# x + beta and the last x(D+1) on GpSimd leave the loop of a state-space and mixture-of-experts kernel

### Which function is being tuned?

```python
def attn(x, A, B, C, D, gamma, beta):          # x: 2 x 2048 x 256
    xB = einsum('bsd,nd->bsn', x, B)
    state = tanh(state @ A.T + xB[t])          # scan over time, 128 states
    y = states @ C.T + D * x + x
    return layernorm(y) * gamma + beta

def ffn(x2, ...):                              # 8 experts, 2 of one half chosen per token
    comb = weights of the two chosen experts   # sigmoid of x2 @ router_weight.T
    routed = sum_e comb[e] * ((silu(x2 @ w_gate[e]) * (x2 @ w_up[e])) @ w_down[e])
    shared = (silu(x2 @ sw_gate) * (x2 @ sw_up)) @ sw_down
    return routed + shared

x  = layernorm(x + attn(x, ...))               # x2 below
x  = layernorm(x + ffn(x, ...))
```

### What was edited?

GpSimd's x + beta of groups 2 and 3 follows that of groups 0 and 1, ahead of group 0's inverse deviations. x + beta of groups 4 and 5 and x(D+1) of group 6 follow those deviations. Group 7's x(D+1) and group 6's x + beta stay in group 0's experts, and group 7's x + beta goes into group 1's. In the scan, C's second products for group 0 move from steps 10 and 11 to 13 and 14, x2's transpositions from 26 to 29 to 27 to 30, and the router's products from steps 30 and 31 to behind step 31. The arithmetic is the same.

```diff
-        PE_AT = {1: (0, 0), 2: (0, 1), 10: (1, 0), 11: (1, 1), 26: (4, 0), 27: (4, 1), 28: (5, 0), 29: (5, 1),
-                 30: (6, 0), 31: (6, 1)}
-        ACT_AT = {27: 5, 29: 6, 31: 7}
+        PE_AT = {1: (0, 0), 2: (0, 1), 13: (1, 0), 14: (1, 1), 27: (4, 0), 28: (4, 1), 29: (5, 0), 30: (5, 1)}
+        ACT_AT = {28: 5, 30: 6, 31: 7}
...
                 if i in PE_AT:
                     e, half = PE_AT[i]
                     piece(e, 0, 0, main, halves=(half,))
+                if i == L - 1:
+                    piece(6, 0, 0, main)
...
-            for n in range(AHEAD):
+            for n in range(AHEAD + 2):
                 pool.wait_ge(xT_turned, T4 * (n + 1))
                 residual(n * T4, T4)
...
             pool.wait_ge(xT_turned, L)
+            for n in range(AHEAD + 2, SKIPPED):
+                residual(n * T4, T4)
+            skip(SKIPPED * T4, T4)
             pool.wait_ge(met_known, 1)
...
-            def group(g, par, first=False, final=False, prepare=True):
+            def group(g, par, first=False, second=False, final=False):
...
                     low(g, e, (par + e) % 2)
-                    if isinstance(g, int) and g < G - SKIPPED and e < T4:
-                        skip((g + SKIPPED) * T4 + e, 1)
-                    elif prepare and T4 <= e < 2 * T4:
-                        residual((g + AHEAD) * T4 + e % T4, 1)
+                    if first and e < T4:
+                        skip((SKIPPED + 1) * T4 + e, 1)
+                    elif first and e < 2 * T4:
+                        residual(SKIPPED * T4 + e % T4, 1)
+                    elif second and T4 <= e < 2 * T4:
+                        residual((SKIPPED + 1) * T4 + e % T4, 1)
...
             group(0, 0, first=True)
-            group(1, 1)
             pool.wait_ge(skip_done, L)
+            group(1, 1, second=True)
             with pool.Fori(1, G // 2 - 1) as two:
                 group(two * 2, 0)
                 group(two * 2 + 1, 1)
-            group(G - 2, 0, prepare=False)
-            group(G - 1, 1, final=True, prepare=False)
+            group(G - 2, 0)
+            group(G - 1, 1, final=True)
```

### What does the profiler show before the change?

One profiled execution on the slowest core, in us unless ns is written; L12 is line 12 of the kernel. 1 busy time (PEld: TensorE's weight loads), 2 busy tenths in 40 slices (PEclk: granted clock), 3 DMA queues, 4 the chain that ended last, 5 costly groups with the idle time before them and its releaser, 6 DMA issues.

```text
span 411.3 us, 7492 instructions
## 1 busy us (share of the span) xinstructions
PE 375.7 (91%) x2563; PEld 247.0 (60%) x2563; DVE 320.3 (78%) x744; ACT 136.7 (33%) x276; POOL 161.4 (39%) x173
## 2 busy tenths in 40 slices
PE   6999998797999989998999899989998999999991
PEld 5889987353666555655565556555654565555561
DVE  2359972679679997899789978997899889974564
ACT  2554233222442243223332333233333333333330
POOL 1863020145434643354235522552256225423232
PEclk9999999999999999999999999999999999999998
DMA  6990000061009110911092007201620152007211
GB/s 209 307 309 2 2 1 2 4 162 44 0 29 160 21 53 17 166 27 41 14 165 40 22 33 162 42 5 47 149 55 0 53 145 62 22 33 163 43 53 51
DMA packets 15902, 29.96 MB, mean 73 GB/s; under 512 B 1720, under 2 KB 4288, under 8 KB 15872
## 3 DMA queue, kind: packets, MB, share of 16 engines
q1 hardware_dynamic: 15872, 29.58, 28.7%
HBM read 25.24 MB, written 4.33 MB: 72 GB/s over the span
## 4 chain that ended last, share of the span: by engine, by line
issue 30%; PE 21%; DVE 20%; POOL 13%; DMA 7%; SPq 5%; ACT 3%; POOLq 1%; DVEq 0%; ACTq 0%
PE bank L385 7%; POOL h L980 7%; PE bank L298 4%; DMA xT<-comb_dram 3%; PE bank L304 3%; PE bank L455 3%; SPq L211 3%; POOL rstd L964 3%; POOL xres L945 3%; DVE xT L854 3%; DVE st L699 3%; DVE xT L858 2%; DMA xres<-in_L_attn_x_dram 2%; DVE wu L732 2%; DMA comb_dram<-combT 1%
## 5 line engine op out<-in xcount | busy, mean ns | idle before, releaser
L980 POOL TENSOR_TENSOR h<-xT,h 128x512 f16<-128x512 f32 x72 | 85.9, 1194 | 191.6 <-ACT h L582 191.6
L455 PE MATMUL bank<-wd,h 128*128 128x256 f16 x864 | 106.1, 273 | 1.5 <-POOL h L980 0.6
L385 PE MATMUL bank<-x2T,wu 128*128 128x512 f16 x432 | 105.9, 381 | 0.0
L385 PE MATMUL bank<-x2T,wg 128*128 128x512 f16 x432 | 105.8, 381 | 0.0
L455 PEld LDWEIGHTS bank<-wd,h 128*128 128x128 f16 x864 | 83.9, 98 | 26.4 <-issue 2.3
L582 ACT ACTIVATE h<-xT 128x512 f16<-128x512 f32 x72 | 45.3, 630 | 141.1 <-DVE xT L858 137.7
L385 PEld LDWEIGHTS bank<-x2T,wu 128*128 128x128 f16 x432 | 42.6, 99 | 51.9 <-issue 1.7
L854 DVE SCALAR_TENSOR_TENSOR xT<-bank,u_un,xT 128x512 f32<-128x512 f32 x64 | 47.5, 743 | 23.2 <-ACT xT L571 22.3
L385 PEld LDWEIGHTS bank<-x2T,wg 128*128 128x128 f16 x432 | 41.7, 98 | 36.1 <-issue 0.5
L571 ACT ACTIVATE xT<-bank,g_un 128x512 f32<-128x512 f32 x72 | 49.1, 682 | 40.8 <-PE bank L385 33.0
L858 DVE TENSOR_TENSOR xT<-xT 128x512 f32<-128x512 f32 x64 | 44.7, 698 | 8.6 <-DMA xT<-comb_dram 6.7
(11 more groups left out here) (122 smaller groups left out, 336.1 us busy)
## 6 DMA issues: line engine op xcount, KB each, us to landing
xT<-comb_dram SPq DMA_DIRECT2D x64, 256.0 KB, 7.3
xres<-in_L_attn_x_dram SPq DMA_DIRECT2D x7, 512.0 KB, 5.9
out_dram<-xskip SPq DMA_DIRECT2D x7, 512.0 KB, 2.6
wd<-in_L_ffn_w_down_dram SPq DMA_DIRECT2D x1, 1024.0 KB, 6.9
xres<-in_L_attn_x_dram SPq DMA_DIRECT2D x2, 256.0 KB, 3.1
out_dram<-xskip SPq DMA_DIRECT2D x2, 256.0 KB, 2.0
B_sb<-in_L_attn_B_dram SPq DMA_DIRECT2D x1, 128.0 KB, 2.3
C_sb<-in_L_attn_C_dram SPq DMA_DIRECT2D x1, 128.0 KB
```

Source lines behind the costliest of these rows:

```text
L385: last = pe.matmul(ps[:, :], w[:, pw, e, m // 3, :], x2T[:, par, px, m // 3, :], start=(m == 0), stop=(m == NUP // 2 - 1))
L455: return pe.matmul(ps_y[t // 2][:, (t % 2) * DM:(t % 2 + 1) * DM], h16[:, e % 3, ph, t * P:(t + 1) * P], wd16[:, pw, e, :], start=start, s ...
L980: nc.gpsimd.tensor_tensor(h16[:, e % 3, 1, :], h[:, b, :], h16[:, e % 3, 0, :], ALU.subtract).then_inc(h_low, 1)
```

### How fast was the old version?

| | before |
|---|---|
| median of 3 runs | 412.2 us |
| the profiled execution's own time | 413.04 us |
| its span in the trace | 411.3 us |
| TensorE busy (matmul) | 375.7 us, 91% |
| VectorE busy | 320.3 us, 78% |
| ScalarE busy | 136.7 us, 33% |
| GpSimd busy | 161.4 us, 39% |
| GpSimd x + beta (L945) | 26 operations, 22.6 us |
| GpSimd x(D+1) (L940) | 14 operations, 20.6 us |
| mean granted TensorE clock | 0.992 |

### What happened to the run time?

New time over old: 0.9966, so close to no change.

The changed kernel took 411.12 us (median of 20 runs, 409.34 to 413.16) against 412.27 us for the kernel before in the same series. The ratio is 0.9966, with a 95% interval of 0.9951 to 0.9981: 1.4 us faster by the ratio, 1.2 by the medians. A second series on one chip, ten runs of the changed kernel and 19 of the kernel before, gave 411.56 against 412.75 us, ratio 0.9971 (0.9952 to 0.9991). In each series one slow execution of the kernel before (647.0 and 646.4 us) is left out of the ratio.

A forecast was written before the change was run, and what follows sets the result against it. In the loop TensorE sets the pace, busy 39.06 of group 5's 41.50 us, otherwise waiting for VectorE, which GpSimd delays. Sum: 412.2 - 6.7 (loop gain) + 4.5 (scan cost) = 410.0 us, range 406.2 to 412.4.

The forecast's parts named there:

- the two large terms: The loop's gain, 6.7 us with group 1 included, and the cost in the scan before group 0, taken as 4.5 us.
- VectorE waits for the running GpSimd operation: On SBUF, a VectorE operation waits until the running GpSimd operation ends; one slips in between two.
- Gain per group of the loop: Groups 2 to 5 lose their x + beta on GpSimd: 1.6 us less each, 6.4 us together.
- Group 1 without x(D+1): Group 1 loses only its x(D+1) on GpSimd: a gain of 0.3 us, as a guess.
- Lag where VectorE splits the weights into pairs of fp16 numbers: Stage of the splits: VectorE gets only gaps, falls behind 2.4 to 4.7 us; C's later second products absorb about 2.6.
- Loss at x2: End of the scan: three GpSimd operations of 2.34 us; x2's last tile some 6 us after the deviation, not 1.4.
- the sum 2.6 + 6 - 4.0 - 0.9: Scan cost, about 3.7 us: deviations' delay plus x2's 6, less VectorE's idle 4.0 and the later transposition's 0.9.
- The predicted cost of 3.7 to 5.5 us: Delay from splits and x2 that goes through to group 0: about 3.7 us, up to 5.5, taken as 4.5.
- the 0.9 us that they absorb: End of the scan: the later transposition of x2 gives 0.9 us, subtracted from the cost.

### Why the prediction held, and what it mis-sized

The main cause: x + beta on GpSimd held up VectorE and through it TensorE, and its removal from the loop gives 6.1 us (the kernel before with it cut out of groups 2 to 5 took 406.41 us against 412.75, ratio 0.9852). But three of the operations that left now run while VectorE writes x2 of group 0, and that takes 4.8 us back (the changed kernel with these three cut to 4 elements took 406.76 us against 411.56). What is left is 1.2 to 1.4 us: 411.1 us against 412.3.

Predicted were 410.0 us (406.2 to 412.4) and faster by over 0.2% with a chance of 0.74. The ratio says 0.34% faster (0.19% to 0.49%). The way and the two large terms were right. Of the 2.2 us that were forecast about half arrived, and one step came out by luck. Point by point:

- VectorE waits for the running GpSimd operation. Right, and the base of everything else. It was read from two operations on five elements that took 1.37 and 1.58 us and ended with GpSimd's operations. The changed kernel repeats it on large ones: 7.47 us for four tiles that take 1.38 with GpSimd idle. The Trainium skill states this as a rule in SBUF — State Buffer, section "Who interferes with whom": an operation of VectorE that takes both ports, or one that reads two inputs from SBUF beside a GpSimd operation that reads SBUF, and the GpSimd operation exclude each other for the whole instruction. This trace agrees. The same section says that on trn2 a reduction never contends, and the 2.55 us of the reduction over 2304 elements are the same at 16.25 us, while GpSimd multiplies, and at 27.65 us, while it is idle for the first 2.2 of them.
- Gain per group of the loop. The sum took 1.6 us a group from the one group without such operations, 6.4 us in all. The groups went from 41.4 to 41.9 us to 39.8 to 40.1 us, 1.67 us each, and the experiment measured 6.1 us in time. Right in size. The way was not only the one told: in one group VectorE's busy time fell by 1.3 us, but 0.4 us more was a wait for an inverse deviation that GpSimd computed behind an x + beta.
- Group 1 without x(D+1), 0.3 us as a guess. It spans 41.87 us against 41.97, in the second trace 41.39: 0.1 to 0.6 us. Not settled, and small.
- Lag where VectorE splits the weights into pairs of fp16 numbers, 2.4 to 4.7 us, because even the single-element scale operations would have to wait, with the later products of C absorbing about 2.6 of it. The size was in the range, the way was wrong: those operations ran in 0.14 to 0.20 us beside a running x + beta. Only the two steps of the first split waited, 1.45 and 1.97 us, and the first layernorm came 3.2 us later. x2 started 2.5 us later, as the sum had it, but the later products of C alone do that already and the lag adds nothing: x2 started 26.71 us after the first split with the later steps alone, 26.72 in the changed kernel, 24.17 in the kernel before.
- Loss at x2. One VectorE operation per gap is right. The arrival was not: x2's last tile was to come some 6 us after the deviation instead of 1.4, which is 4.6 us later, but the sum added the whole 6. Measured were 7.47 us instead of 1.38, so 6.1 later. The two slips cancel; with 4.6 in place of 6 the sum 2.6 + 6 - 4.0 - 0.9 would have given 2.3 us and not 3.7. That this term fits is luck.
- The predicted cost of 3.7 to 5.5 us, taken as 4.5, shows as 4.04 us in the start of group 0, or 4.2 counted from the first split: 0.5 for the later steps, 0.05 more with the two further x + beta beside the splits, and 3.65 for the three operations at x2.
- What was mis-sized: the forecast lies 1.1 us below the median. The gain was taken as 6.7 us and measured 6.1; the cost was taken as 4.5 us and measured 4.8 (with 1.4 us either way). The sum let the time lost in the scan be only the time by which group 0 starts later, and had no term for the clock: executions with a mean granted clock of 0.989 or more took 410.5 us, those below it 411.5, and the median clock was 0.984 instead of 0.992. That is about 0.7 us in the median, so the clock may be the larger part of the miss; the split between these terms is within the noise of the runs.
- The later steps of the scan were priced at nothing beside the 0.9 us that they absorb. Alone they took 412.58 against 412.75 us (ratio 1.0006, 0.9991 to 1.0020). Right within the noise of the times; the traces show 0.5 us.

By sums: 6.1 us gained less 4.8 us lost at x2 gives 1.3 us, and measured were 1.4 and 1.2. The rest, group 1's gain and the cost of the later steps, is about half a microsecond each at most and of opposite sign.

### What carries over to other kernels?

Work that an engine does "for free" off the critical path is not free if it excludes another engine for the length of each instruction: take it out of the loop, but look at what the other engine does where it lands, and in which order it will get its turns. Long instructions back to back are costly against a row of short ones, which gets one turn per gap: four operations of 0.35 us became 7.5 us. Another place for these three operations was not tried here; GpSimd is idle for 15.4 us behind them, until group 0's first low half.

### What did the runs show of the hardware?

- VectorE operations with a scalar on one fp32 element per partition (L660 to L666, 0.14 to 0.20 us) ran beside a GpSimd operation on SBUF that ran from 34.50 to 36.87 us; one on five int32 elements (L657) took 1.58 us and ended with the GpSimd operation before it.
- The exclusion works both ways: four x + beta took 10.43 us where four lone ones would take 9.4 (2.35 each). The fourth, at 36.81 us, took 3.48 us; the first step of the first split, which had waited, ran until 38.09.
- Two stops of 2.1 us of TensorE at the end of the scan went with a lower mean granted clock in most executions (median 0.984 against 0.992). The profiled ones, at 0.990 and 0.992, do not show it: their one stretch at 0.64 or 0.65 near the start of group 0 has its like in the kernel before, at 0.61. A single profile can miss this; the clocks of all executions show it.
